# Order of the rounds on TensorE and ScalarE, and who adds x at the end

### What does this kernel compute?

```python
x = L0_attn_x                                    # 32 x 256 x 128, f32
xn = layernorm(x)
# attention: q, k, v, w from qkvw = xn @ w_qkvw; rows of 2 numbers, 16 queries by 16 keys
scores = q @ k.swapaxes(-2, -1) * scale
attn = softmax(scores)
o = (attn @ v).swapaxes(1, 2).reshape(B, S, dim)
s = o * w.reshape(B, S, dim) @ w_out
# experts: each token goes through the one of 8 that scores highest
y = xs + relu(h @ W1e.T + b1e) @ W2e.T + b2e     # h: layernorm of xs with gamma, beta
g = silu(alpha * y + (1 - alpha) * xn)
out = x + s * g
```

### Which lines change?

In every round but the last, order(n) now gives sums = -1: TensorE does sum_parts(n) ahead of everything else of the round, and ScalarE does exp(n+1), then the copy of these sums, ahead of the qkvw copies. The quad sums stand behind the second expert tile in more rounds. The expert tiles are dealt out a little differently (one tile moves from round 28 to round 10), and so are the gates and products of the last rounds. Units 10 to 15 of the output (WHOLE = 10) get x added on VectorE and a plain store by SyncE; their x is loaded early into buffers that are free by then.

```diff
--- before.py
+++ after.py
@@ -54,7 +54,7 @@
 NS = NBG * NQ
 
 FFN_AT = 2
-FFN = [0] * FFN_AT + [2, 3, 3, 3, 3, 4] + [2, 2, 2, 2, 3, 3, 2, 4] * 2 + [2, 2, 3, 3, 4]
+FFN = [0] * FFN_AT + [2, 3, 3, 3, 3, 4] + [2, 2, 3, 2, 3, 3, 2, 4] + [2, 2, 2, 2, 3, 3, 2, 4] + [2, 2, 3, 3, 3]
 FFN += [0] * (NS - len(FFN))
 assert sum(FFN) == FT
 DVE_ADDS = 3
@@ -71,8 +71,9 @@
 FIRST_ALONE = NU - NI
 UC = 4 * P
 GATE_ORDER = [0, 1, 2, 3, NU - 1] + list(range(4, NU - 1))
-GATES = {NS - 3: 3, NS - 2: 6, NS - 1: 5}
-PRODUCTS = {NS - 2: 2, NS - 1: 6}
+GATES = {NS - 3: 3, NS - 2: 9, NS - 1: 2}
+PRODUCTS = {NS - 2: 2, NS - 1: 8}
+WHOLE = 10
 
 
 class Count:
@@ -124,10 +125,10 @@
 
 
     if n == NS - 1:
-        return 2, 0, 1
+        return 2, -1, 1
     if late_uses(n) or unit_alone(n) is not None:
-        return 1, 0, 2
-    return (0, 0, 1) if step_uses(n) else (0, 0, 2)
+        return 1, -1, 2
+    return 0, -1, 1
 
 
 def result_uses(n):
@@ -357,7 +358,8 @@
         z_home += [x_bg[:, u * 4:(u + 1) * 4, :].rearrange("p k d -> p (k d)") for u in range(NI)]
         z_home += [xnT[:, u * NF:(u + 1) * NF] for u in range(NI)]
 
-        x_last = QK[:, :, :, :, :, :].rearrange("p a b c r h -> p (a b c r h)")[:, 0:NF]
+        x_home = [QK[:, :, :, :, :, :].rearrange("p a b c r h -> p (a b c r h)")[:, n * NF:(n + 1) * NF] for n in range(4)]
+        x_home += [Bb[:, n * NF:(n + 1) * NF] for n in range(4)]
 
         def tok_of(b):
 
@@ -462,18 +464,22 @@
                         if k + NW1 < FT:
                             load_w1(k + NW1)
 
+            sp.wait_ge(prod_ready, NS)
+            sp.wait_ge(added, 16 * (NS - DVE_ADDS))
+            for u in range(WHOLE, NU):
+                sp.dma_start(x_home[u - WHOLE].rearrange("p (k d) -> p k d", d=D), fin_rows(xf, u)).then_inc(xl_in, 16)
             for n in range(NYS):
                 sp.wait_ge(y_out[n], 16 * (FT // NYS))
             sp.wait_ge(filled["qkvw"], NBG * NI * 4)
             for u in GATE_ORDER:
                 sp.dma_start(z_home[u].rearrange("p (k d) -> p k d", d=D), fin_rows(z_dram, u)).then_inc(z_in[u], 16)
-            sp.wait_ge(prod_ready, NS)
-            sp.dma_start(x_last.rearrange("p (k d) -> p k d", d=D), fin_rows(xf, NU - 1)).then_inc(xl_in, 16)
             sp.wait_ge(x_out, 16 * NG)
-            sp.wait_ge(res_ready, NU)
-            sp.dma_start(fin_rows(outf, NU - 1), z_home[NU - 1].rearrange("p (k d) -> p k d", d=D)).then_inc(last_out, 16)
-            sp.wait_ge(last_out, 16)
-            sp.wait_ge(res_out, 16 * (NU - 1))
+            for u in range(WHOLE, NU):
+                home = z_home[u] if u == NU - 1 else proj_home[u]
+                sp.wait_ge(res_ready, u + 1)
+                sp.dma_start(fin_rows(outf, u), home.rearrange("p (k d) -> p k d", d=D)).then_inc(last_out, 16)
+            sp.wait_ge(last_out, 16 * (NU - WHOLE))
+            sp.wait_ge(res_out, 16 * WHOLE)
 
         @block.gpsimd
         def _(pool):
@@ -588,7 +594,7 @@
                     add_y(k)
                     done = k + 1
             pool.wait_ge(x_out, 16 * NG)
-            for u in range(NU - 1):
+            for u in range(WHOLE):
                 add_res(u)
 
         @block.scalar
@@ -792,13 +798,15 @@
                 for q in range(NQ):
                     n = bg * NQ + q
                     late, sums, quads = order(n)
+                    if 1 <= n < NS - 1:
+                        exp(n + 1)
+                    if sums < 0:
+                        evac_parts(n)
                     for kind, c, j in step_uses(n):
                         evac(kind, c, j, next_bank(kind, c, j), (q // 2 + 2) % NI)
                     alone = unit_alone(n)
                     if alone is not None:
                         evac("one_oT", alone, 0, next_bank("one_oT", alone, 0))
-                    if 1 <= n < NS - 1:
-                        exp(n + 1)
                     ffn = ffn_tiles(bg, q)
                     for m in range(MOST):
                         if m < len(ffn):
@@ -1058,6 +1066,8 @@
 
             for bg in range(NBG):
                 for q in range(NQ):
+                    if order(bg * NQ + q)[1] < 0:
+                        sum_parts(bg * NQ + q)
                     for kind, n, j in step_uses(bg * NQ + q):
                         i = (q // 2 + 2) % NI
                         if kind == "qkvw" and i == 0 and j == 0:
@@ -1395,13 +1405,19 @@
                 dve.wait_ge(sg_ready, GATE_ORDER.index(u) + 1)
                 if u == NU - 1:
                     dve.wait_ge(proj_ps, u + 1)
-                    z = z_home[u].rearrange("p (g d) -> p g d", g=4)
-                    own.step(dve, dve.tensor_tensor(z, z, part_ps[:, :, 0:D], ALU.mult))
-                    dve.wait_ge(xl_in, 16)
-                    dve.tensor_tensor(z_home[u], z_home[u], x_last, ALU.add).then_inc(res_ready, 1)
+                    home = z_home[u]
+                    z = home.rearrange("p (g d) -> p g d", g=4)
+                    ins = dve.tensor_tensor(z, z, part_ps[:, :, 0:D], ALU.mult)
                 else:
                     dve.wait_ge(proj_ready, u + 1)
-                    dve.tensor_tensor(proj_home[u], proj_home[u], z_home[u], ALU.mult).then_inc(res_ready, 1)
+                    home = proj_home[u]
+                    ins = dve.tensor_tensor(home, home, z_home[u], ALU.mult)
+                if u < WHOLE:
+                    ins.then_inc(res_ready, 1)
+                else:
+                    own.step(dve, ins)
+                    dve.wait_ge(xl_in, 16 * (NU - WHOLE))
+                    dve.tensor_tensor(home, home, x_home[u - WHOLE], ALU.add).then_inc(res_ready, 1)
 
             dve.wait_ge(b2_ready, 48)
             products = iter(range(NU))
@@ -1426,11 +1442,9 @@
                         product(u)
                 if up:
                     halved = halve(n + 2, SZ // 16, halved)
+                    subtract(n + 2, halved)
                 if n + 1 < NS:
                     exp_v(n + 1, 0)
-                if up:
-                    subtract(n + 2, halved)
-                if n + 1 < NS:
                     exp_v(n + 1, 1)
             result(NS - 1, weigh(NS - 1, invert(NS - 1)))
             for u in products:
```

### Where does the old version spend its time?

How to read it: one execution, slowest core, us unless ns; L and a number is a source line. 1 busy time by engine, 2 the same in 40 slices (tenths; PEclk the granted TensorE clock), 3 DMA queues, 4 the chain that set the end, 5 groups by cost and what they waited for, 6 DMA issues and landing times.

```text
span 604.9 us, 18890 instructions
## 1 busy us (share of the span) xinstructions
PE 479.3 (79%) x7575; PEld 365.0 (60%) x7575; DVE 549.0 (91%) x698; ACT 358.4 (59%) x860; POOL 315.4 (52%) x254
## 2 busy tenths in 40 slices
PE   1766767287998989899979879899888979789561
PEld 1445765165767667677657657667666767566341
DVE  6997999999999999979999998899999999894852
ACT  3787355166765657578637456686564747355831
POOL 4578888787788786222444522224425224443164
PEclk9998659599998989999989999999999999898975
DMA  9999916468788877665687766566767766762999
GB/s 242 275 375 326 340 47 224 97 142 185 140 197 199 165 163 152 140 123 106 132 213 168 136 142 133 115 120 127 155 143 134 165 128 129 150 119 52 286 116 140
DMA packets 86180, 100.47 MB, mean 166 GB/s; under 512 B 6544, under 2 KB 69072, under 8 KB 82256
## 3 DMA queue, kind: packets, MB, share of 16 engines
q0 software_dynamic: 25472, 48.13, 43.3%
q1 hardware_dynamic: 60528, 51.11, 29.9%
q10 hardware_dynamic: 96, 0.03, 0.0%
HBM read 44.56 MB, written 28.47 MB: 121 GB/s over the span
## 4 chain that ended last, share of the span: by engine, by line
DVE 37%; PE 28%; issue 11%; DMA 10%; ACT 7%; POOL 3%; SPq 2%; POOLq 0%; DVEq 0%; ACTq 0%
PE part_ps L991 7%; DVE EXY L1334 7%; DVE Bb L1288 7%; DVE EXY L1280 6%; DVE EXY L1322 5%; DMA z_dram<-XH 5%; PE bank L1026 5%; DVE WW L1314 4%; PE bank L1016 4%; PE bank L867 4%; DMA WW<-w_dram 3%; PE bank L1003 2%; PE bank L959 1%; DVE WW L1342 1%; DMA z_dram<-EXY 1%
## 5 line engine op out<-in xcount | busy, mean ns | idle before, releaser
L1334 DVE TENSOR_TENSOR EXY<-EXY,VW 128x2048 f32<-128x2048 f32 x64 | 145.9, 2282 | 15.6 <-ACT EXY L736 9.1
L991 PE MATMUL part_ps<-EXY,ident 32*32 32x384 f32 x4096 | 126.0, 510 | 27.6 <-DVE EXY L1334 19.3
L550 POOL DMA_INDIRECT z_dram<-XH x72 | 126.8, 1761 | 29.4 <-issue 19.8
L563 POOL DMA_DIRECT2D EXY<-Bb x29 | 27.5, 949 | 188.3 <-DVE Bb L1288 179.9
L544 POOL DMA_INDIRECT xs_dram<-XH,slot x64 | 109.0, 1703 | 19.5 <-issue 19.5
L991 PEld LDWEIGHTS part_ps<-EXY,ident 32*32 32x32 f32 x4096 | 68.0, 105 | 68.4 <-issue 23.5
L786 ACT ACTIVATE parts<-part_ps 128x1536 f32<-128x1536 f32 x32 | 46.5, 1453 | 80.2 <-PE part_ps L991 80.2
L749 ACT ACTIVATE WW<-bank,WW 128x128 f32<-128x128 f32 x288 | 82.7, 383 | 17.1 <-PE bank L1016 17.1
L1016 PE MATMUL bank<-WW 128*128 128x128 f32 x576 | 81.4, 286 | 7.6 <-DMA WW<-w_dram 4.7
L1026 PE MATMUL bank<-WW 128*128 x576 | 86.4, 296 | 0.0
L1016 PEld LDWEIGHTS bank<-WW 128*128 128x128 f32 x576 | 74.9, 202 | 10.2 <-DMA WW<-w_dram 5.9
(11 more groups left out here) (176 smaller groups left out, 639.2 us busy)
## 6 DMA issues: line engine op xcount, KB each, us to landing
EXY<-Bb POOLq DMA_DIRECT2D x29, 1024.0 KB
WW<-w_dram SPq DMA_DIRECT2D x72, 258.0 KB
xs_dram<-Bb POOLq DMA_DIRECT2D x6, 780.0 KB, 10.2
XH<-xs_dram SPq DMA_DIRECT2D x72, 65.0 KB, 2.4
z_dram<-EXY SPq DMA_DIRECT2D x8, 512.0 KB, 6.6
out<-in_L_attn_x SPq DMA_DIRECT2D x8, 512.0 KB, 11.0
EXY<-in_L_attn_x SPq DMA_DIRECT2D x7, 512.0 KB, 5.7
x_bg<-in_L_attn_x SPq DMA_DIRECT2D x6, 512.0 KB
```

The source lines that it names most:

```text
L550: pool.indirect_dma_start(out=z_dram, in_=ysb[:, k % NYS, :], in_offset=None, out_offset=bass.IndirectOffsetOnAxis(ap=xs[:, k % NXS, D + 1 ...
L991: ins = pe.matmul(part_ps[cols, i, 0:3 * N], ident[rows, rows], triple(n)[rows, :, key * N:(key + 1) * N], start=(g == 0), stop=(g == H // ...
L1334: ins = dve.tensor_tensor(view(triple(n)[:, ev_at(n) + d, :]), view(triple(n)[:, e_at(n), :]), keys(VW[:, m, d, 0, p0:p0 + HP, :]), ALU.mult)
```

### How long did it take before?

| what | value |
|---|---|
| median of 3 runs | 607.41 us |
| the profiled execution's own time | 606.72 us |
| its span in the profile | 604.9 us |
| VectorE (DVE) busy | 549.0 us, 91% |
| TensorE (PE) busy | 479.3 us, 79% |
| ScalarE (ACT) busy | 358.4 us, 59% |
| GpSimd (POOL) busy | 315.4 us, 52% |

### What was expected?

VectorE was taken to bound the kernel up to about 545 us. From 607.4 us, 8 (steady waits), 7.5 (last rounds), 3 (stores) and about 1 (GpSimd's queue) gave 588 us, between 579 and 598.

### Did it help?

| what | before | after |
|---|---|---|
| median | 607.02 us (4 runs, 604.95 to 611.38) | 582.99 us (4 runs, 582.23 to 583.84) |
| the profiled execution's own time | 606.72 us | 583.17 us |
| its span | 604.9 us | 581.3 us |
| VectorE busy | 549.0 us, 91% | 554.1 us, 95% |

What follows compares the result with a forecast made beforehand.

Steps and rivals of the forecast that it cites:

- VectorE bounds the kernel up to 545 us: Steady rounds: VectorE, busy 549.0 us, sets the time, standing still where products wait for an exponential queued behind qkvw copies.
- The exponential at the head of ScalarE's round takes 8 us of waits away, and TensorE's part still fits: Steady rounds: 8 of some 12.5 us of VectorE's waits go; TensorE's shorter round fits; a qkvw wait may return 1-2 us.
- What the forecast took for a risk: Head of every round: TensorE waits in order for the products, so its qkvw units and expert tiles finish late.
- 12.5 us of such waits: VectorE's two lines of waits hold 15.5 us; 3.03 us lies in the last rounds, leaving some 12.5 in steady rounds.
- The last rounds end 7.5 us earlier, net, because the sums and the exponential come ahead: Last rounds: waits of 4.93, 3.03 and 3 us go, against 3.5 us of added VectorE additions; net 7.5 us earlier.
- where 3 of 7.05 were to go: Before the last reciprocal: 3 us goes as sum_parts(31) passes the transposition; quad sums still stand behind it.
- Up to the last reciprocal 11 us were counted: Last rounds: waits of 4.93 us before the reciprocal, 3.03 before the product, and 3 before the last reciprocal go.
- The five additions, counted at 3.5 us: Last rounds: VectorE adds x for five more units at 0.69 us each, costing 3.5 us.
- Plain stores and a shorter queue of GpSimd end it 4 us sooner: Kernel's end: plain stores land in 6.8 us against 9.6, counted as 3 us; GpSimd's shorter issue queue gives about 1.
- TensorE falls behind and VectorE waits 0.7 us a round: Strongest way to not faster: VectorE waits 0.7 us in 32 rounds, 22 us, ending near 610; slower by over 1%: 0.03.

### Why was the prediction right on the time, and where steps of it failed?

The forecast was 588 us, 579 to 598; measured were 582.99 us against 607.02 (ratio 0.9595, 0.9541 to 0.965). The time lies in the range partly by luck: the order of the rounds gave what was forecast for another reason, and the last rounds gained by a part of the change that the forecast did not count.

The gain has two halves. The first, 2.1%, is the order of the rounds: with the whole new order, but the old dealing of tiles, gates and products and the old stores (x added on VectorE for one unit only), the kernel took 596.48 us, ratio 0.9786. Two moves make it together: TensorE sums the round's products before anything else, and ScalarE takes the exponential, then the copy of these sums, before the qkvw copies. This took away VectorE's waits in the steady rounds (9.9 us up to its last score product), and VectorE is the engine that is full there. Neither move pays by itself. With the exponential moved alone in the kernel before, 615.65 us (1.0092): VectorE waited 14.1 us in 6 times for partial sums. With the changed kernel's sums put back behind the first expert tile, 602.79 us (0.9896). With its exponential put back behind the copies, 627.93 us (1.0328): VectorE waited 46.9 us in 15 times for the exponential, and 2.5 us in the changed kernel.

The second half, 1.9%, is how the expert tiles, gates and products are dealt out to the rounds. With the new order and the new dealing, but the old stores, the kernel took 585.88 us, ratio 0.9592, so the dealing took it from 0.9786 to there, and the stores added nothing that the times show (0.9595 with them). The traces put most of it in the last rounds, between VectorE's last score product and its last instruction (one traced execution of each kernel):

| kernel | us |
|---|---|
| before | 62.3 |
| exponential ahead alone | 62.4 |
| new order, old dealing, old stores | 64.6 |
| new order, new dealing, old stores | 56.8 |
| changed kernel | 56.8 |
| changed kernel, sums back | 57.0 |
| changed kernel, exponential back | 63.0 |

So the last rounds became shorter only with the new dealing and the exponential ahead together; the place of the sums gave nothing there.

Point by point:

- "VectorE bounds the kernel up to 545 us": right. It is 95% busy after, and an undisturbed round, 14.76 us before, is its own work.
- "The exponential at the head of ScalarE's round takes 8 us of waits away, and TensorE's part still fits": this step failed in its attribution. The exponential's place was priced as if it stood alone, and alone it costs 0.9%. It delays the qkvw copies, TensorE then waits for banks (14.7 us in 10 times, 2.0 us before), and the sums behind it in TensorE's order reach VectorE late. What the forecast took for a risk, that TensorE starts its round with the sums, is what makes the move pay. One line of waits (who released it) gave about the right size for the pair and the wrong reason.
- Its size: 8 us counted, 9.9 measured (10.7 at the last score product, of which 0.8 were there in the start). The forecast read 12.5 us of such waits in the steady rounds; it was 10.9, as 1.58 us more of them lay in the last rounds. On the other side each undisturbed round became 0.12 us longer by VectorE's earlier subtraction, which the forecast left out. With the subtraction put back the changed kernel took 583.65 us (0.9573 against 0.9595): the 0.12 us came back, and one wait of 2.7 us with it.
- "The last rounds end 7.5 us earlier, net, because the sums and the exponential come ahead": this step failed too. 5.5 us were measured, but not by that cause: with the new order alone the stretch was 64.6 us, with 7.01 us of wait before the last reciprocal where 3 of 7.05 were to go. The sum has two mis-sized terms besides, which partly cancel. Up to the last reciprocal 11 us were counted and 6.1 came (53.35 us before, 47.24 after). The five additions, counted at 3.5 us, did not make VectorE end later: from the last reciprocal to its last instruction 9.55 us pass with them and 9.64 with the old stores, since VectorE then waits 3.5 us for ScalarE.
- "Plain stores and a shorter queue of GpSimd end it 4 us sooner": in the traces the tail became 7.4 us shorter (10.3 us from VectorE's last instruction to the end before, 2.9 after), and with the accumulating stores put back it was 8.7. GpSimd's seven last issues took 1.3 us each before (588.18 to 597.35 us), so they ran beyond VectorE's end at 594.6; and the last plain store landed in 2.5 us after, in 6.8 before. But the times do not show this worth: 585.88 us with the old stores, ratio 0.9592, is the changed kernel's within the interval, and the trace with the 8.7 us is the slowest of four executions, of which two took 583.5 and 583.6 us.
- "TensorE falls behind and VectorE waits 0.7 us a round": did not happen. VectorE waited for TensorE's quad sums 7.4 us in three times, all in the last five rounds.

The Trainium skill bears on the stores (DMA: Bandwidth & Descriptors, section SWDGE vs HWDGE vs iDMA): an accumulate during the transfer has to be issued from GpSimd, a plain one goes from SyncE or ScalarE. The trace agrees with this split: the ten units that still need x added by the transfer go out on GpSimd's queue, and the six to which VectorE has added it on SyncE's.

On VectorE the subtraction directly behind the halving it depends on started 0.32 us after it, an independent product 0.20 us. The Trainium skill (VectorE: DVE Perf Modes, section The DRAIN you can't avoid) says of chained copies that a semaphore between them costs nothing extra. No run here has the same instructions with and without one; what the rounds show is the price of the dependent order, 14.88 against 14.76 us.

What stays open: which part of the new dealing gives its 1.9%. Gates, products and expert tiles were not tried apart. A pause of TensorE in the transposition of round 27 was 1.41 us in the changed kernel, 4.57 with the old dealing and stores, and 5.45 with the old stores alone, and VectorE's wait for the sums of that round was short in the first (0.91 us) and long in the other two (6.16 and 3.83 us), so a few us of such differences may be the pause's. Nor were the sums moved first alone in the kernel before, nor the quad sums, which also stand earlier in more rounds, put back alone; how much of the 2.1% is theirs is not known.

### What carries over to other kernels?

When an engine waits for an item queued behind others, moving that item ahead delays the others: look for who waits for them next, and for what stands behind those in that engine's own order. Moves on two in-order engines are worked out as a pair, and the releaser named beside a gap tells which item came last, not that moving it alone will pay. When a change has several parts, take one out at a time before crediting a stretch to any of them: here the last rounds owed their gain to the dealing of the work, which had not been counted. At a kernel's end, count the time from the last arithmetic to the end of the span by itself, with the issue time of every queued transfer (1.3 us each here) and the landing of the last one, and then check the times too: a shorter tail in a trace did not show in them here.

### What did the runs show of the hardware that was not expected?

- TensorE paused for 1.4 to 5.5 us inside one stream of small 32x32 matmuls, waiting for nothing that the profile shows, in the same transposition of the program in four kernels and with different lengths (1.94, 1.41, 4.57, 5.45 us), with 15 of its matmuls left in the first and third and 38 in the others. One of its pauses (4.40 us) lay on the chain that ended last in the kernel before. During two of them (572 to 576.5 us in the kernel before, 514.5 to 519 us with the old dealing and stores) the instruction queue moved one piece of 0.02 MB. Whether that is the cause was not tested.
- A plain 256 KB store landed in 6.8 us behind seven accumulating stores that GpSimd had just issued, and in 2.5 us as the last of six plain ones. With the accumulating stores back it took 7.4 us. What of it is the neighbours' doing was not tried apart.
